# Convolution of the second time tile: from VectorE to TensorE, as products with diagonal matrices built by ScalarE

**Profile.** One profiled execution on the slowest core, in us unless ns is written; L12 is line 12 of the kernel. 1 busy time (PEld: TensorE's weight loads), 2 busy tenths in 40 slices (PEclk: granted clock), 3 DMA queues, 4 the chain that ended last, 5 costly groups with the idle time before them and its releaser, 6 DMA issues. The chain is left out here.

```text
span 4118.3 us, 111735 instructions
## 1 busy us (share of the span) xinstructions
PE 3858.1 (94%) x44034; PEld 2530.6 (61%) x44034; DVE 3047.6 (74%) x9953; ACT 1677.9 (41%) x5296; POOL 292.5 (7%) x362
## 2 busy tenths in 40 slices
PE   3999999999999999999999999999769999997995
PEld 3566666666656666665666666666457888875442
DVE  9888888888878888887888888875545544552798
ACT  3334433333433333333333333433234434443675
POOL 1000000000000000000000000000000000001343
PEclk8999999999999999999999999999989999998998
DMA  7121111112111111211111112100043343333353
GB/s 287 28 37 27 27 35 27 31 31 37 27 28 27 35 27 32 38 29 28 27 35 27 32 30 37 27 17 15 12 166 123 130 157 141 122 112 123 123 184 112
DMA packets 387862, 266.94 MB, mean 65 GB/s; under 512 B 288953, under 2 KB 322233, under 8 KB 384292
## 3 DMA queue, kind: packets, MB, share of 16 engines
q1 hardware_dynamic: 365648, 184.21, 17.8%
q0 software_dynamic: 17696, 66.79, 4.2%
q10 hardware_dynamic: 4020, 9.10, 0.6%
HBM read 176.48 MB, written 83.92 MB: 63 GB/s over the span
## 5 line engine op out<-in xcount | busy, mean ns | idle before, releaser
L387 PE MATMUL bank<-buf,buf 128*16 128x256 f32 x32768 | 1872.3, 380 | 62.5 <-DVE buf L705 52.9
L387 PEld LDWEIGHTS bank<-buf,buf 128*16 128x16 f32 x32768 | 906.0, 97 | 883.1 <-DVE buf L705 78.9
L841 PE MATMUL bank<-buf,buf 128*128 128x256 f32 (+1 forms) x3072 | 1036.7, 337 | 2.7 <-DVE buf L1012 2.7
L842 PE MATMUL bank<-buf,buf 128*128 128x256 f32 (+1 forms) x3072 | 978.3, 318 | 0.0
L843 PE MATMUL bank<-buf,buf 128*128 128x256 f32 (+1 forms) x3072 | 977.4, 318 | 0.0
L599 DVE SCALAR_TENSOR_TENSOR buf<-buf,buf,buf 128x256 f32<-128x256 f32 x1920 | 870.6, 480 | 0.8 <-issue 0.8
L683 DVE STREAM_TRANSPOSE buf<-bank 128x256 f32<-128x256 f32 x1024 | 459.9, 449 | 449.4 <-PE bank L387 409.3
L556 ACT ACTIVATE buf<-buf 128x96 f32<-128x96 f32 x1024 | 290.4, 284 | 1136.6 <-DVE buf L688 1136.0
L841 PEld LDWEIGHTS bank<-buf,buf 128*128 128x128 f32 x3072 | 581.2, 189 | 253.3 <-issue 215.2
L843 PEld LDWEIGHTS bank<-buf,buf 128*128 128x128 f32 x3072 | 583.3, 190 | 41.3
L842 PEld LDWEIGHTS bank<-buf,buf 128*128 128x128 f32 x3072 | 584.2, 190 | 38.5
(11 more groups left out here) (139 smaller groups left out, 2906.5 us busy)
## 6 DMA issues: line engine op xcount, KB each, us to landing
buf<-in_wk SPq DMA_DIRECT2D x16, 2048.0 KB, 9.6
buf<-in_wv SPq DMA_DIRECT2D x16, 2048.0 KB, 9.3
buf<-in_xT SPq DMA_DIRECT2D x62, 496.0 KB, 3.8
buf<-in_xB SPq DMA_DIRECT2D x32, 512.0 KB, 3.6
expert_in_scratch<-buf POOLq DMA_DIRECT2D x16, 1024.0 KB, 22.6
x_scratch<-buf SPq DMA_DIRECT2D x32, 512.0 KB, 9.6
buf<-expert_in_scratch SPq DMA_DIRECT2D x16, 1024.0 KB, 11.6
expert_out_scratch<-buf POOLq DMA_DIRECT2D x64, 256.0 KB, 4.7
```

Source lines behind the costliest of these rows:

```text
L387: last = mm(gate_ps[hf][32 * j:32 * j + B, 0:HCOLS], hist[:, k, at_step(slot_at)], wh[:, k, j * GCOLS + hf * HCOLS:j * GCOLS + (hf + 1) * ...
L841: nc.tensor.matmul(out, left[0], right[0], start=first, stop=False)
L842: nc.tensor.matmul(out, left[0], right[1], start=False, stop=False)
```

**Old kernel.**

- device time, median of 3 runs: 4121.78 us (4120.27 to 4122.02)
- the profiled execution: 4119.96 us
- its span: 4118.3 us
- mean granted TensorE clock: 0.98
- instructions: 111735

**Task.**

```
conv = conv_b + sum over k < 16 of x_pad[:, k:k+L, :] * cond[k]     # depthwise, causal, one weight per tap and feature
proj = conv @ Wp + bp;  B_t = softplus(proj[:, :64]);  C_t = tanh(proj[:, 64:]);  u = x @ Ws + bs
state = decay * state + dt * B_t * u;  y = C_t * state;  x = x + y @ Wo + bo
a = x_t @ Wx + b + h @ Wh;  i, f, o = sigmoid, g = tanh;  c = f * c + i * g;  h = o * tanh(c)       # LSTM
```

**Change tried.** A second window (`window1`) is loaded for tile 1. ScalarE writes 64 diagonal 128 x 128 matrices (16 taps x 4 blocks) into the buffer that is to hold Wh: each is the identity scaled by one tap's 128 weights. TensorE forms the convolution of tile 1 as 16 accumulated fp32 products for each block, in the two PSUM banks of `input_products`, and ScalarE copies the sums out with the bias. Wh is loaded after that, and DVE no longer convolves tile 1. On PE, project of tile 1 goes ahead of `input_products`, whose 16 blocks are cut in two halves around outputs of tile 1; on ACT, `keep_inputs` is cut to match, with `split_high` of tile 1 still behind all of it. `window1` lies behind the routing's buffers in one that is free in the preamble. The order of the LSTM's tiles isn't edited.

More of the change, by code:

```diff
@@ L160, in recur_phase @@
              "xw_summed", "xw_ready", "x2_done", "halo_ready", "share_ready", "weighed", "mixed",
-             "rows_turned", "rows_ready", "index_ready", "scattered", "pool_passed", "sp_passed", "center_landed"]
+             "rows_turned", "rows_ready", "index_ready", "diag_ready", "conv1_summed", "conv1_ready", "scattered", "pool_passed", "sp_passed", "center_landed"]
     s = {n: ctx.enter_context(nc.semaphore("rc_" + n)) for n in names}
-    halves = ["window_landed", "x2_stored", "g_done", "turned", "pre_ready", "ifo_ready", "g_ready", "terms_ready",
+    halves = ["window_landed", "window1_landed", "x2_stored", "g_done", "turned", "pre_ready", "ifo_ready", "g_ready", "terms_ready",
               "c_ready", "tc_ready", "h_ready"]
@@ L188, in later, with by_vector @@
         return not (isinstance(n, int) and n < first)
+    def by_vector(m):
+        return m if isinstance(m, int) and m == 0 else m - 1
     def two(q):
@@ L205, in load_window @@
             def load_window(m, q):
-                sp.wait_ge(s["conv_done"], CONVS * (m - 1) + CONVS // 2 * (q + 1))
+                sp.wait_ge(s["conv_done"], CONVS * (m - 2) + CONVS // 2 * (q + 1))
                 sp.sem_inc(s["sp_passed"], 1)
-                sp.wait_ge(s["u_part"], 2 * (m - 1) + q + 1)
+                sp.wait_ge(s["u_part"], q + 1 if isinstance(m, int) and m == 2 else 2 * (m - 1) + q + 1)
                 sp.sem_inc(s["sp_passed"], 1)
@@ L215, in _ @@
                 sp.dma_start(window[:, two(q), HALO:], x_dram[:, two(q), 0:LTILE]).then_inc(s["window_landed"][q], 16)
+            for q in range(2):
+                sp.dma_start(window1[:, two(q), :], x_dram[:, two(q), LTILE - HALO:2 * LTILE])\
+                    .then_inc(s["window1_landed"][q], 16)
             load_center(0)
-            for m in range(1, 4):
-                for q in range(2):
-                    load_window(m, q)
-                if m < 3:
-                    load_center(m)
+            for q in range(2):
+                load_window(2, q)
+            for m in range(1, 3):
+                load_center(m)
+            for q in range(2):
+                load_window(3, q)
             sp.wait_ge(s["steps"], 13)
@@ L331, in project @@
             def project(m, q):
-                pe.wait_ge(s["conv_done"], CONVS * m + CONVS // 2 * (q + 1))
+                if isinstance(m, int) and m == 1:
+                    pe.wait_ge(s["conv1_ready"], 2 * (q + 1))
+                else:
+                    pe.wait_ge(s["conv_done"], CONVS * by_vector(m) + CONVS // 2 * (q + 1))
                 if q == 0 and later(m, 1):
@@ L340, in inputs @@
             def inputs(m, q):
-                pe.wait_ge(s["window_landed"][q], 16 * (m + 1))
+                second = isinstance(m, int) and m == 1
+                if second:
+                    pe.wait_ge(s["window1_landed"][q], 16)
+                else:
+                    pe.wait_ge(s["window_landed"][q], 16 * (by_vector(m) + 1))
                 if q == 0 and later(m, 1):
@@ L344, in inputs @@
                 for k in (2 * q, 2 * q + 1):
-                    last = mm(u_ps, ws[:, k, :], window[:, k, HALO:], start=k == 0, stop=k == KD - 1)
+                    last = mm(u_ps, ws[:, k, :], (window1 if second else window)[:, k, HALO:], start=k == 0,
+                              stop=k == KD - 1)
                 last.then_inc(s["u_part"], 1)
+            def convolve1(k):
[5 more added lines that the diff above has]
+                last.then_inc(s["conv1_summed"], 1)
             def outputs(m, q):
@@ L406, in _ @@
                 inputs(1, q)
+            for q in range(2):
+                project(1, q)
             pe.wait_ge(s["wx_ready"], KD)
-            for q in range(NBLK):
+            pe.wait_ge(s["conv1_ready"], KD)
+            for q in range(NBLK // 2):
                 input_products(0, 0, q)
             for q in range(2):
-                project(1, q)
-            for q in range(2):
                 outputs(1, q)
+            for q in range(NBLK // 2, NBLK):
+                input_products(0, 0, q)
             for q in range(2):
@@ L533, in _ @@
                 a(scratch[:, i:i + 1], scratch[:, i:i + 1], ACT.Ln, bias=1.0).then_inc(s["small_ready"], 1)
+            act.wait_ge(s["consts"], 8)
+            act.wait_ge(s["cond_landed"], 16)
+            for k in range(KD):
+                for i in range(TAPS):
+                    a(diag[:, TAPS * k + i, :], ident, ACT.Copy, scale=taps[:, k, i:i + 1]).then_inc(s["diag_ready"], 1)
             act.wait_ge(s["wx_landed"], 16)
@@ L585, in convolve @@
             def convolve(m, q, first, last):
+                base = CONVS * by_vector(m) + CONVS // 2 * q
                 if first == 0:
-                    dve.wait_ge(s["window_landed"][q], 16 * (m + 1))
+                    dve.wait_ge(s["window_landed"][q], 16 * (by_vector(m) + 1))
                     if later(m, 1):
@@ L597, in convolve @@
                     else:
-                        dve.wait_ge(s["conv_done"], CONVS * m + CONVS // 2 * q + o - 1)
+                        dve.wait_ge(s["conv_done"], base + o - 1)
                         v.scalar_tensor_tensor(out=conv[:, k, :], in0=src, scalar=taps[:, k, i:i + 1],
@@ L788, in _ @@
                 split_low(0, 0, q)
-            for q in range(2):
-                convolve(1, q, 0, CONVS // 2)
             convolve(2, 0, 0, CONVS // 2)
```

**Outcome.** The kernel needs nearly the same time, 0.26% less.

The changed kernel takes 4110.08 us (median of 11 runs, 4107.68 to 4113.65), the kernel before 4120.76 us (median of 11): 10.7 us or 0.26% less; the ratio of the two is 0.9974, with a 95% interval from 0.9965 to 0.9984. In the two profiled executions the first turn, the LSTM's first step on DVE, moves from 118.98 to 109.72, that is by 9.26 us, and the span from 4118.3 to 4108.6, by 9.7. First turn to last turn takes 2869.4 us before and 2869.2 after, so the LSTM keeps its pace, as the prediction took it, and nearly all of the gain is made in the preamble. One execution of all those reported here, of the kernel before with 18 idle products added, took 13847.71 us, more than three times the others, and is left out of its ratio.

A forecast was written before the change was run, and what follows sets the result against it. DVE was taken to set when the LSTM starts. 25.7 us removed, less 1.9 for the late project and 11.2 net for the new wait, gives 12.6 us: 4121.78 to 4109 us, range 4104 to 4117.

The forecast's parts named there:

- What was removed: DVE's preamble: 64 instructions convolving tile 1 and the wait behind them go, 25.7 us.
- The new wait: DVE, before split_low of tile 1, waits about 12 us for ACT's split_high behind the Wx copies; 11.2 us net.
- the sum: First turn: 25.7 us removed, less 1.9 and 11.2, comes 12.6 us earlier, at 106.4.
- The late project: PE's project of tile 0, half 1, ends 1.9 us late behind the second and third block of products.
- rival (a): TensorE's clock falls in two preamble pauses, 1.7 to 2.6 us each: 4111 with one, 4113 to 4114 with both; chance 0.20.
- the prediction's own signs: Preamble timelines: DVE hole 10 to 13 us, first turn 105 to 109; blocks after 78 at clock 0.50 mean rival (a).
- faster by more: Time faster by more than 0.2%, below 4113.5: chance 0.78, from the forecast nearly whole, (b) and half of rival (a).
- The diagonals: 64 scaled copies on ACT at 0.31 us each, 20 us from 16.4 to 36, hidden.
- The moved load: Wh issued at about 57 instead of 11; zero fill then lies over window 3's load, costing 0, at most 1 us.
- (b): The whole 25.7 us less 1.9 comes through from DVE's preamble: 4098; chance 0.04.
- (d): Late copies of tile 1's sums on ACT hold DVE; 8 us late gives 4117; chance 0.09 with other early lateness.
- (c): TensorE stays at the low clock for the 64 products, project 19.1 us late: 4126; chance 0.05.

The follow-up runs named there:

- both ways around it: Changed kernel with ACT's split_high of tile 1 ahead of the last 8 copies: 4103.78 us; or DVE's tile 2 second-half convolution ahead of split_low: 4105.69 us.
- half a pad: Changed kernel with 9 tiny unread TensorE products ahead of the loop: 4113.97 us, ratio 0.9982 to the kernel before.
- the convolution in the hole: Changed kernel with DVE making the second half of tile 2's convolution ahead of split_low of tile 1: 4105.69 us.
- the blocks whole: Changed kernel with all 16 Wx blocks ahead of outputs of tile 1, and all 16 keep_inputs ahead of state_high: 4112.06 us.
- the pauses filled: Changed kernel with 7 fp32 products and 22 Wx products, all unread, added in TensorE's two pauses: 4100.54 us.
- split ahead with the fill behind Wx: Changed kernel with split_high of tile 1 ahead of the last 8 keep_inputs and POOL's zero fill waiting for Wx instead of Wh: 4098.6 us.

**Why the prediction came out as it did.**

**What was removed.** The 25.7 us of DVE's work went, as said.

**The new wait** was right in its place and cause, and near in size: 12.37 us measured against about 12, ended by split_high behind the last copy, and both ways around it removed it. From the start of tile 2's first half to the start of its second half the changed kernel takes 12.3 us longer than the kernel before, where the sum had 11.2. The second fall of the clock stands in this. With half a pad the clock stayed at 1.00 over 80 to 84, behind a pause of 2.81 us:

```profile
94.46 1.29 DVE L717 TENSOR_TENSOR buf<-buf,buf 128x512 fp32r<-128x512 f32 x2 [11.66 <-ACT buf L523]
...
108.19 0.45 DVE L734 STREAM_TRANSPOSE buf<-bank 128x256 f32<-128x256 f32 x1
```

The hole before the soft part is the same there (4.19 us), and the first turn is 1.5 us earlier than 109.72: that is the price of the second fall. Without it the new wait takes 10.8 us, a little less than the sum had.

**The late project** is the step that failed in size: 1.9 us was forecast, 4.1 measured (64.43 against 60.33). The sum took TensorE to stay at 2.4 GHz through the pause ahead of half 0. In the profiled execution it fell, as rival (a) had it, and the second and third block ran at 1.2 GHz until 36.3. Where it didn't fall (the profiled runs of the convolution in the hole and of the blocks whole, and with the pauses filled), the hole is 2.58 us instead of 4.20, so the first fall costs 1.6. The rest of the difference, 0.6, is the products: their 64 instructions start at 33.6 there, not at 33.3, and take 13.9 us to the next project, not 13.7. The Trainium skill (TensorE: Matmul & The Clock Gate, on how oscillation bites in real kernels) says that pauses between bursts send the array back to half rate each time. The trace of the changed kernel agrees for both pauses, but over all traces it isn't each time: of the seven profiled kernels that have the first pause unfilled two show no fall in it, and of the seven that have a second pause of 2.8 to 2.9 us two show none there.

So for this execution the sum was 25.7 - 4.1 - 12.3 = 9.3, and for the forecast 12.6: 3.3 us apart, of which the two falls are 3.1. With the pauses filled the first turn comes at 106.6, where the sum had 106.4. By the prediction's own signs the profiled execution is rival (a) and not the forecast: the blocks behind the second pause begin at clock 0.50, and the first turn, at 109.72, is outside 105 to 109. The prediction gave that rival a chance of 0.20 and priced each fall at 1.7 to 2.6 us; measured are 1.6 and 1.5.

That the time, 4110.08, still came out 1.1 us from the forecast of 4109 is in part luck. The forecast started from 4121.78, the median of 3 runs; from 4120.76, that of 11, the same 12.6 us give 4108.2. The two medians differ by 10.7, between the forecast and rival (a) with both falls, and the wide spread of the runs (6 us, against 2.2 with the pauses filled) fits a clock that falls in some executions and not in others; that wasn't traced run by run. One sum of the prediction doesn't come out: its shares for "faster by more", 0.62, 0.04 and half of 0.20, make 0.76 at most and not 0.78.

**The diagonals** were 0.294 us each instead of 0.31. They started 2.5 us later than I took them to, because the last small load on ACT's queue ended later. Window 1, 992 KB in two loads, is what was added to the transfers of that stretch; that it is the cause is argued, not shown. The prediction had window 1 cost nothing, and in the changed kernel nothing that sets the end noticed.

**The moved load** hid, as said: window 3 landed at 107.1 and was wanted at 111.9, where the prediction had 109 and 108.5 and up to 1 us of cost. The experiments showed how thin this cover is: 9 us off the first turn and it was the next thing late.

**The rivals.** (a) is what the profiled execution shows. (b), the 25.7 us less 1.9 coming through, is excluded by the hole of 12.37 us; (d), the sums' copies holding DVE, by DVE's timeline, which has no hole before the convolution at 64.43; (c), TensorE at 1.2 GHz throughout, by the windows, where the clock is back at 36.3 while the products run.

**What to carry to other kernels.**

Work taken off the bounding engine is worth what the next wait in line leaves of it, and that wait is found in the order of another engine's queue: here one line of ACT's order held DVE for 12 us, and moving it brought the first turn forward by 9.3. After each gain look at which transfer has lost its cover; a load that was hidden by 5 us isn't hidden any more when the start moves by 9. And a comparison of two kernels that differ in their instruction count needs the loop's stalls read beside it, before a few microseconds are put down to the edit.

**What the runs showed of the hardware that I had not expected.**

TensorE's loop stalls at each jump back, for 1.6 to 6.8 us at a time, and how long depends on how many instructions stand ahead of the loop: 9.4 and 8.7 us in all for the two kernels, 4.8 with 18 tiny products added, 13.2 with 9. Loads of 496 and 512 KB that take 3.4 to 3.6 us by themselves took 11 to 21.5 us under the zero fill. And the granted clock fell up to 1.4 us after TensorE had taken up work again, and the length of the pause alone doesn't say whether it falls: behind the first pause it fell after 2.5 and 2.6 us without work (half a pad; split ahead with the fill behind Wx) and stayed up after 3.0 and 3.1 (the convolution in the hole; the blocks whole).
